# GpSimd makes the low parts of token sum s1 at the beginning of each gate/up chunk

### Which function is being tuned?

```python
x = _layernorm(x + attn(x, Wq, bq, Wk, bk, Wv, bv, Wo, bo))
# feed-forward part
xf = x / 128.0
gate = einsum('bsh,ih->bsi', xf, w_gate)
up = einsum('bsh,ih->bsi', xf, w_up)
inter_q = trunc(clip(silu(gate) * up * 128.0, -128.0, 127.0)).astype(int8)
down = einsum('bsi,hi->bsh', inter_q, w_down)
out = trunc(clip(down * 128.0, -128.0, 127.0)).astype(int8)
return _layernorm(x + out)
```

### What was edited?

POOL takes the four subtractions that make the low parts of s1, at the beginning of each chunk, and DVE's list goes from the low part of t1 to the low parts of s4. A semaphore of its own counts POOL's four slices, and PE's product of t1 and s1 in the first pair waits for it slice by slice. The count that DVE's slices are waited for by leaves s1 out.

```diff
 X_ORDER = ("a11", "a12", "s3", "a22", "s2", "s1", "s4")
+BY_POOL = "s1"
+READY_ORDER = tuple(n for n in X_ORDER if n != BY_POOL)
...
+    pool_ready = sem("pool_ready")
...
+    def ready_count(chunk, name, k):
+        return (chunk * len(READY_ORDER) + READY_ORDER.index(name)) * HK + k + 1
...
+        def split_x(chunk, name):
+            src = made[name] if chunk == 0 else x_raw[name]
+            for k in range(HK):
+                pool.wait_ge(xo_hi, x_count(chunk, name, k))
+                nc.gpsimd.tensor_tensor(x_lo[name][:, k, :], src[:, k, :], x_hi[name][:, k, :].bitcast(F32),
+                                        ALU.subtract).then_inc(pool_ready, 1)
...
         for chunk in range(FCHUNKS):
+            split_x(chunk, BY_POOL)
             n_last = PAIRS - 1
...
             split_w(chunk, first(0), "t1")
-            split_x(chunk, "s1", range(HK))
             split_x(chunk, "s4", range(HK))
             sum_rest(chunk)
...
                 if begin:
-                    pe.wait_ge(xo_ready, x_count(chunk, side, k))
+                    if side == BY_POOL:
+                        pe.wait_ge(pool_ready, chunk * HK + k + 1)
+                    else:
+                        pe.wait_ge(xo_ready, ready_count(chunk, side, k))
```

More of the change, by code:

```diff
@@ L1293, in sync @@
         store_x1(per_u - 1, 0)
-        sp.wait_ge(xo_ready, x_count(0, "s3", HK - 1))
+        sp.wait_ge(xo_ready, ready_count(0, "s3", HK - 1))
         load_pair(1, 1)
@@ L2144, in rest_product @@
             for k in range(HK):
-                pe.wait_ge(xo_ready, x_count(chunk, name, k))
+                pe.wait_ge(xo_ready, ready_count(chunk, name, k))
                 mm = three(ps, "rest", x_hi[name], x_lo[name], k, k_half * HK + k, first and k == 0,
```

### What does the profiler show before the change?

The page is one execution under the profiler, slowest core; times in us unless marked ns, Lnnn a source line. Parts: engine busy times, 40 slices in busy tenths (PEclk is TensorE's granted clock), DMA queues, the critical chain, the costliest instruction groups (busy, mean ns, idle before and its releaser), DMA issues.

```text
span 1995.9 us, 28880 instructions
## 1 busy us (share of the span) xinstructions
PE 1949.7 (98%) x10376; PEld 1589.3 (80%) x10376; DVE 1357.5 (68%) x1879; ACT 974.5 (49%) x1278; POOL 166.2 (8%) x92
## 2 busy tenths in 40 slices
PE   8999999999999999999999999999999999999997
PEld 6878888888877777788888888888778888888885
DVE  3234677576578876887777777566987777776445
ACT  4335666566566751654444445222754444445222
POOL 0001111112123322000000002000000000002000
PEclk9999999999999999999999999999999999999999
DMA  6458457657676459311111113654321111114222
GB/s 202 143 174 278 127 173 237 191 191 222 181 229 225 157 156 300 127 64 42 63 61 44 63 42 94 226 157 152 141 97 51 63 42 63 45 39 171 73 71 86
DMA packets 210001, 262.62 MB, mean 132 GB/s; under 512 B 106640, under 2 KB 164112, under 8 KB 205968
## 3 DMA queue, kind: packets, MB, share of 16 engines
q1 hardware_dynamic: 209936, 261.76, 40.4%
HBM read 198.82 MB, written 62.91 MB: 131 GB/s over the span
## 4 chain that ended last, share of the span: by engine, by line
PE 82%; DVE 8%; ACT 3%; DMA 2%; SPq 2%; issue 2%; ACTq 0%; DVEq 0%
PE bank L2138 37%; PE tile_ps L861 25%; PE bank L2179 16%; PE bank L1174 1%; PE pv_ps L884 1%; PE scores_ps L873 1%; SPq L412 1%; DVE v_diag L737 1%; SPq L1194 1%; DVE s_lo L1712 1%; DMA w_raw<-in_w_qkv 1%; DMA x1t_scratch<-x_tok 1%; DMA o_raw<-o_scratch 0%; DMA o_scratch<-o_out 0%; DVE t_lo L1712 0%
## 5 line engine op out<-in xcount | busy, mean ns | idle before, releaser
L861 PE MATMUL tile_ps<-x_hi,w_hi 128*128 128x512 f32 x768 | 302.9, 394 | 9.5 <-DVE x_lo L722 9.3
L861 PE MATMUL tile_ps<-x_lo,w_hi 128*128 128x512 f32 x768 | 300.0, 391 | 0.0
L861 PE MATMUL tile_ps<-x_hi,w_lo 128*128 128x512 f32 x768 | 299.9, 390 | 0.0
L727 DVE TENSOR_TENSOR w_lo<-w_raw,w_hi 128x1024 fp32r<-128x1024 f32 x96 | 128.2, 1336 | 229.2 <-ACT w_hi L584 227.7
L2179 PE MATMUL bank<-inner,down_hi 128*128 128x512 f32 x704 | 226.8, 394 | 1.4 <-DVE down_lo L1712 1.4
L2179 PE MATMUL bank<-inner,down_lo 128*128 128x512 f32 x672 | 215.3, 392 | 0.0
L2138 PE MATMUL bank<-s_hi,t_hi 128*128 128x512 f32 x504 | 198.8, 395 | 3.3 <-issue 2.9
L2138 PE MATMUL bank<-s_hi,t_lo 128*128 128x512 f32 x504 | 197.7, 392 | 0.0
L2138 PE MATMUL bank<-s_lo,t_hi 128*128 128x512 f32 x504 | 196.0, 389 | 0.0
L861 PEld LDWEIGHTS tile_ps<-x_hi,w_hi 128*128 128x128 f32 x768 | 144.8, 188 | 44.7 <-DVE w_lo L727 7.7
L861 PEld LDWEIGHTS tile_ps<-x_hi,w_lo 128*128 128x128 f32 x768 | 144.7, 188 | 30.4
(11 more groups left out here) (175 smaller groups left out, 3724.0 us busy)
## 6 DMA issues: line engine op xcount, KB each, us to landing
w_raw<-in_w_qkv SPq DMA_DIRECT2D x96, 512.0 KB, 3.8
pair_raw<-in_w_gu SPq DMA_DIRECT2D x84, 512.0 KB, 4.3
qkv_scratch<-stage SPq DMA_DIRECT2D x96, 256.0 KB, 3.0
down_raw<-in_w_d SPq DMA_DIRECT2D x32, 704.0 KB, 4.1
q_in<-qkv_scratch SPq DMA_DIRECT2D x8, 1024.0 KB, 6.6
k_in<-qkv_scratch SPq DMA_DIRECT2D x8, 1024.0 KB, 9.0
v_in<-qkv_scratch SPq DMA_DIRECT2D x8, 1024.0 KB, 11.4
o_scratch<-o_out SPq DMA_DIRECT2D x16, 512.0 KB, 7.4
```

The lines of the kernel that those rows point to most:

```text
L727: nc.vector.tensor_tensor(w_lo[s][:], w_raw[s][:], w_hi[s][:].bitcast(F32), ALU.subtract).then_inc(w_ready[s], 1)
L861: last = nc.tensor.matmul(tile_ps[s][:], w[s][:, k, :], x[:, k, :], start=(k == 0 and n == 0), stop=(k == KT - 1 and n == 2))
```

### What were the times without the change?

| | before |
|---|---|
| time, median of 3 runs (lowest to highest) | 1995.71 us (1994.83 to 1996.07) |
| the profiled execution's own time, and its span | 1997.66 us, 1995.9 us |
| PE busy | 1949.7 us, 98% |
| DVE busy | 1357.5 us, 68% |
| ACT busy | 974.5 us, 49% |
| POOL busy | 166.2 us, 8%, 92 instructions |
| mean granted clock of TensorE | 0.995 |

### What was predicted before the run?

PE, busy for 98% of the span, was taken as the bound, so only shortening its idle gaps would help. Gains of 0.6 and 2.4 us summed to 3.0 us, from 1995.7 to 1992.8 us, range 1990.8 to 1995.3.

### Faster or slower?

About level: a run takes 0.21% more time than it did.

The changed kernel takes 2000.25 us (median of 12 runs, 1998.51 to 2003.8). The kernel before, run beside it, takes 1996.32 us (12 runs, 1994.53 to 1999.68). The ratio is 1.0021, with a 95% interval from 1.0014 to 1.0029: about 4 us slower, where 3 us less was forecast.

A forecast was written before the change was run, and what follows sets the result against it.

The forecast's parts named there:

- PE's gaps at the beginning of a chunk: Chunk beginning: PE idles 1.31 us ahead of t4 in the first, 2.75 us ahead of t3 in the second, awaiting DVE and ACT.
- a DVE list without the low parts of s1 gives 3.0 us: Beginning of both chunks: taking four of eight low parts from DVE saves 0.6 + 2.4 = 3.0 us.
- 2.4 forecast: Second chunk: DVE's low parts would end at about 1413.8 instead of 1416.28, a gain of 2.4 us.
- 0.6 forecast: First chunk: the last low part of s4 follows ACT's casts, ending near 831.2 instead of 831.83, a gain of 0.6 us.
- four low parts remain on DVE and take about 2.4 us: DVE's stretch of 4.9 us at a chunk's beginning: four of eight low parts remain, about 2.4 us.
- GpSimd's price: POOL at a chunk's beginning: an estimated 1.3 us a slice, 5.3 us for four, ending ahead of t1 and off the path.
- The strongest way to the other side: POOL and DVE side by side: slices take 2.6 us or more, DVE's neighbours double, PE waits for s1; about 1999 us.
- slower by over 0.2%: Whole kernel: the outcome of a time more than 0.2% above the kernel before, given a chance of 0.04.

### Why was the prediction wrong?

The kernel is about 4 us slower (2000.25 us against 1996.32 us) because in these traces GpSimd's subtractions and DVE's own did not run at the same time: a DVE subtraction begun beside one of GpSimd's was held until half a microsecond after that one's end, and DVE's stretch of low parts sets when PE gets its operands at the beginning of a chunk. In the trace after, a DVE subtraction of 128x512 that was held took 1.78 us and the next one started 1.71 us after it, in place of 0.60 us. In the second chunk four were held; that is 4 x 1.1 = 4.4 us added for 4 x 0.6 = 2.4 us taken off the list, 2.0 us lost; the trace shows 2.01 us. In the first chunk three were held, since GpSimd's first slice ran while DVE waited for ACT: the low parts of s4 took 5.09 us in place of 2.49 us, the shorter list gave 0.3 us back, and 2.28 us were lost.

The Trainium skill, on the page "SBUF — State Buffer" in the section "Who interferes with whom", states that a DVE instruction with two SBUF inputs contends with a GpSimd instruction that reads SBUF, and not with one that only writes it. The traces agree: 1.78 us for such a DVE operation beside GpSimd's subtraction, 0.69 us beside its memset. In the trace before, beside one cast of GpSimd that reads a single tile (4.55 us), a DVE addition with one input in PSUM took its usual 0.69 us and a DVE subtraction with both inputs in SBUF 2.68 us in place of about 1.6 us.

Point by point:

- That PE's gaps at the beginning of a chunk come from DVE's and ACT's chain of low parts, sums, silu and casts, and that a shift of the sums is carried to the end: right. After the change the loss at the sums (2.28 us and 2.03 us) and the loss at the start of PE's next long stretch without a wait (2.28 us and 2.01 us) are the same.
- That a DVE list without the low parts of s1 gives 3.0 us: right where GpSimd doesn't read. With GpSimd's subtractions replaced by memsets, which read nothing, the kernel took 1993.73 us, 2.67 us under the kernel before (0.2 to 3.8 us by the interval). By its trace 2.43 us come from the second chunk (2.4 forecast) and 0.33 us from the first (0.6 forecast). The first chunk was mis-sized: four low parts at 0.60 us each had to follow ACT's first cast of s4, where the forecast let only one follow the last cast. (From 1995.7 us the sum also comes to 1992.7 us and not to 1992.8 us, which is of no weight.)
- That four low parts remain on DVE and take about 2.4 us: this is the step that failed. It priced DVE's remaining operations at their pace without GpSimd beside them; the stretch had 4.4 us added to it in the second chunk and 2.6 us in the first. With GpSimd's subtractions put beside DVE's unchanged list, and nobody waiting for them at the beginning of the chunk, the kernel took 2002.35 us against 1996.40 us: that cost alone makes it slower.
- That GpSimd's price is 1.3 us a slice, and that it is off the path: the two slices begun while DVE waited took 1.30 us each, the other six 1.48 to 1.76 us. Its result was in time, since PE has no gap in the product that waits for it; but GpSimd was on the path through DVE, which it held up.
- The strongest way to the other side, the two engines holding each other up, at about 1999 us, named what happened, and "slower by over 0.2%" had a chance of 0.04 (the measured 0.21%, with 0.14% to 0.29% as its interval, lies on that border). DVE's neighbours more than doubled (0.68 to 1.78 us), but PE did not wait for s1. The condition was too strict: GpSimd's slices did not have to take 2.6 us, 1.7 us were enough. That the time came near 1999 us is in part luck.

The trace of the kernel before had the price already, in the timeline beside GpSimd's bias additions, and it was not read:

```profile
786.57 2.12 DVE L1818 TENSOR_SCALAR x<-y_tok,moments,rstd 128x1024 f32<-128x1024 f32 x1
...
794.18 2.63 POOL L1381 TENSOR_TENSOR x_tok<-x_tok,bo 128x1024 f32<-128x1024 f32 x1 [6.05 <-DMA x_tok<-in_x]
...
794.46 1.22 DVE L1804 TENSOR_TENSOR y_tok<-bank,x_tok 128x1024 f32<-128x1024 f32 x1
...
799.15 2.71 POOL L1381 TENSOR_TENSOR x_tok<-x_tok,bo 128x1024 f32<-128x1024 f32 x1 [2.33 <-DMA x_tok<-in_x]
...
799.53 2.87 DVE L1712 TENSOR_TENSOR a_lo<-a_raw,a_hi 128x512 fp32r<-128x512 f32 x1
```

The low part of a11 that fell on GpSimd's addition at 799.15 took 2.87 us, four times its usual 0.68 us. The addition with one input in PSUM ("bank") beside the other one took 1.22 us, as always. Both facts stood there: which operations are held, and for how long. They show two things more. Operations with two SBUF tiles are not the only ones held: the scaling of one tile at 786.57, begun while GpSimd's addition of 784.87 to 788.13 ran, took 2.12 us, where the same scaling at 798.80, begun ahead of an addition, took 0.81 us. And who is held goes by who began first: a DVE subtraction begun at 784.66, ahead of that same addition, took its usual 1.23 us, and the addition took 3.26 us, where most take 2.4 us.

### What carries over to other kernels?

Work moved from DVE to GpSimd was not free for DVE here, where GpSimd's operations read SBUF and DVE's have two inputs there: each GpSimd operation beside them cost DVE about its own length beside DVE less one DVE operation (1.7 - 0.6 us), more than the 0.6 us that the move saved. Before such a move, look in the trace for DVE operations of the same form beside any GpSimd operation, and price the neighbours by those, not by the median. By these traces GpSimd costs DVE nothing where what it does reads nothing (shown by the memsets), or where DVE's operations have an input in PSUM (read from the trace before; no run here moved work there).

### What did the runs show of the hardware that was not expected?

The two engines alternate strictly, operation by operation, over a run of four, and both are stretched: GpSimd's slice to 1.75 us (its shortest, in the first chunk, was 1.30 us), DVE's subtraction from 0.68 us to 1.78 to 1.80 us.

PE's clock fell behind the longer gaps. Busy time by stretch, first after the change, behind the gaps of 2.42 and 4.77 us, and then before it, behind the gap of 2.75 us (columns: stretch; length; busy us and count of PE, PEld, DVE, ACT, POOL; granted clock; DMA):

```profile
836.80:841.00 4.20, 4.12 (x11) 3.30 (x12) 3.51 (x5) 2.56 (x5) 0.00 (x0) 0.59 0.00 0
1423.30:1428.00 4.70, 4.64 (x11) 3.71 (x12) 4.03 (x6) 3.12 (x5) 0.00 (x0) 0.51 0.01 2
...
1420.90:1425.50 4.60, 4.58 (x20) 3.81 (x21) 3.97 (x6) 3.02 (x5) 0.00 (x0) 1.00 0.01 2
```

In the second chunk the granted clock was near the lower of the two levels (1.2 of 2.4 GHz), and 11 matmuls ran in 4.7 us, where the trace before the change has 20 in 4.6 us at the same place. Behind the gap of 2.75 us before the change it had stayed at 1.00, and behind the gap of 2.42 us after it fell to 0.59, so the length of the gap alone does not decide it; what does stays open. It cost nothing here: PE made it up out of its next gaps (1.31 and 1.30 us ahead of t4 before, none after; in the second chunk also a later one of 0.53 us), and the loss was the same, about 2.3 and 2.0 us, at the sums ahead of the slow stretch and at PE's long stretch behind it.
